# Ternary sums of six pairs in group 1, half sums and roundings a unit later, and a reordered start

## The chip, the core and the metric

The program runs on one core of one Trainium2 chip. Its time is the device time of one execution in microseconds. The kernel before took 1481.78 us (median of three runs, 1478.89 to 1482.83). One further execution was profiled; it took 1489.6 us, and its span from first to last instruction is 1487.8 us.

## The reference

A gated feed-forward block with ternary down weights. The batch has 64 sequences of 128 tokens with 512 features, the hidden size is 2048.

```python
def ref(x, cond, norm_w, up_w, down_w):
    scale = cond @ norm_w.T + 1.0
    ms = jnp.mean(x * x, axis=-1, keepdims=True)
    h = x * (scale[:, None, :] * jax.lax.rsqrt(ms + EPS))
    u = h @ up_w.T
    val, gate = jnp.split(u, 2, axis=-1)
    h = val * jax.nn.gelu(gate, approximate=False)
    # act_quant: round to 8 bits by the largest magnitude of each token
    # weight_quant: clip(round(w / mean|w|), -1, 1), scaled by mean|w|
    y = act_quant(h) @ weight_quant(down_w).T
    return y + x
```

## The kernel before

The 64 sequences are worked in 16 groups of four (512 tokens). A group has eight **units** of 256 hidden features each. In a unit TensorE makes seven products of 12 matmuls (`product`, L1393): the 2x2 block product with seven instead of eight multiplications (Strassen's scheme in Winograd's form), each operand split in a high and a low fp16 part. The order of a unit is V1, V2, T2, T3, T1, T4, G2. Of its seven weight blocks two stay in `wres`; five come from DRAM into one of two halves of `wwin` (`load_weights`, L395), for the next unit while one runs. ScalarE copies products out of PSUM (`copy_p1` L737, `copy_u2` L743, `copy_p7` L768), takes two gelus (L772, L780) and the magnitudes of the unit before (`magnitude`, L763). VectorE adds (L1015, L1020, L1025), multiplies values by gates (L1034, L1040), scales and rounds the group before (L1059, L1069) and keeps a running maximum (L1050).

The rounded hidden values of group g are multiplied by the ternary down weights one group later: `down(g)` is called after the units of group g+1, also as seven products. These need sums of the quantised blocks (GpSimd, `sum_quantised`, L639 to L645) and, once for all groups, sums of the ternary weights: four subtractions for each of eight pairs of row blocks (`sum_ternary`, L622, L625, L627, L630), made in group 2 behind the quantised sums of each unit. The second one (L625) overwrites a ternary block in place. Group 0 alone is multiplied plainly (`down_first`, L1532), from the unchanged ternary blocks, between the units of group 1 and group 2.

The same GpSimd queue, in strict order, also prepares the rows of the next group: `rms` (L526 to L532) behind ScalarE's squares; then, behind VectorE's `scale_tile` (L1008), `split_rows` (L565 to L575) and, behind ScalarE's copies (`high_rows` L698, `high_sums` L706), `split_sums` (L581). SyncE turns the results with DMA transposes into `hT` (`turn_first` L381, `turn_sums` L387); product T2 of the next group's first unit needs the second of them.

In group 0 the up weights are scaled, turned by TensorE, split and stored while the units of group 0 run (`row_scales`, `weight_high`, `weight_low`, `make_t`, `store_weights`). Their stages come by `load_stage` (L355); ScalarE sums the rows of a stage with `sum_rows` (L722).

The ternary weights are made in group 1. `sum_magnitudes` (L791) sums the magnitudes of four row sets on ScalarE, the last three halves at the end of group 0; VectorE folds them (L1281), TensorE spreads the sum (L1482), VectorE makes the mean (`weight_mean`). Then, in units 1, 2, 3 and 5, ScalarE rounds one row set (`add_round`, L800), VectorE clips it into `vb` in `tmpw` (`clip_down`, L1131, L1133) and SyncE turns it into `tern` (`turn_down`, L470).

At the start ScalarE issues the loads of `norm_w` and `cond`; SyncE loads the rows of group 0 and two stages. ScalarE takes the squares of rows 0, scales them, takes the squares of rows 1, sums the rows of stage 0, and scales rows 1 (L815). `scale_bd` (L1162) is stored to DRAM by SyncE, which waits for it before it issues the rows of group 1 and, behind them, stage 2.

Of the kernel before, what the change touches and what calls it, by code (L numbers as in the profile page):

```python
# [6 lines left out]
F16 = mybir.dt.float16  # L7
# [36 lines left out]
def bass_bitlinear_glu_kernel(  # L44
# [30 lines left out]
    with ExitStack() as ctx:  # L75
# [121 lines left out]
        xn_ready = sem("xn_ready")  # L197
# [154 lines left out]
        def _(sp):  # L352
# [63 lines left out]

            load_rows(xres[:, 0, :, :], 0, 0, x0_loaded[0])
# [48 lines left out]
            def turn_down(i):  # L466
                sp.wait_ge(vmin_ready, i + 1)
                t = ROUND_ORDER[i]
                dst = tern[:, :].rearrange("p (k d) -> p k d", k=NF)[:, :, t * P:(t + 1) * P]
                sp.dma_start_transpose(dst, vb).then_inc(down_turned, 16)  # L470
# [43 lines left out]
        def _(pool):  # L514
# [102 lines left out]
            def sum_ternary(k):  # L617

                if k == 0:
                    pool.wait_ge(down_turned, 16 * KD)  # L620
                    pool.wait_ge(down_ready, TG)
                pool.tensor_tensor(tern_t1(k), tern_block(k, 0, 1), tern_block(k, 0, 0),  # L622
                                   ALU.subtract).then_inc(tsum_ready, 1)
                pool.wait_ge(tsum_ready, 4 * k + 1)
                pool.tensor_tensor(tern_block(k, 0, 1), tern_block(k, 1, 1), tern_block(k, 0, 1),  # L625
                                   ALU.subtract).then_inc(tsum_ready, 1)
                pool.tensor_tensor(tern_t2(k), tern_block(k, 1, 1), tern_t1(k),  # L627
                                   ALU.subtract).then_inc(tsum_ready, 1)
                pool.wait_ge(tsum_ready, 4 * k + 3)
                pool.tensor_tensor(tern_t4(k), tern_block(k, 1, 0), tern_t2(k),  # L630
                                   ALU.subtract).then_inc(tsum_ready, 1)
# [15 lines left out]
            def group(g, first=False):  # L647

                for k in range(NU):
# [14 lines left out]
            prepare(2)  # L664
            group(2, True)
# [13 lines left out]
        def _(act):  # L679
# [122 lines left out]
            act.dma_start(nw, norm_w.rearrange("(k p) c -> p k c", p=P)).then_inc(nw_loaded, 16)  # L802
            act.dma_start(cnd, cond).then_inc(nw_loaded, 16)
            for p in range(2):
# [3 lines left out]
                if p == 1:  # L808
                    sum_rows(0, 0)
                    sum_rows(0, 1)  # L810
                act.wait_ge(rstd_ready, 2 * p + 2)
                for half in range(2):
                    w = xres[:, p, half, :]
                    at = 2 * p + half
                    act.activation(w, w, ACT.Copy, scale=rstd[:, at:at + 1]).then_inc(xn_ready, 1)  # L815
# [16 lines left out]
            weight_high(0, 0)  # L832
            act.wait_ge(hs_ready, TG)
            high_operand(A11)
            high_operand(A12)
            weight_high(0, 1)
            weight_high(0, 2)
            high_sum(S3)
            high_operand(A22)
            high_sum(S1)  # L840
            weight_high(0, 3)
            copy_p1(0, 0)
            weight_high(0, 4)
            high_sum(S2)
            sum_rows(1, 0)
            copy_p7(0, 0)
            weight_high(0, 5)
            sum_rows(1, 1)
            high_sum(S4)
            weight_high(0, 6)  # L850
# [33 lines left out]
            for c in range(2, NU):  # L884
# [42 lines left out]
                if c == 7:  # L927
                    sum_magnitudes(2, 1)
                    sum_magnitudes(3, 0)
                    sum_magnitudes(3, 1)  # L930
            magnitude(0, NU - 1)

            def group(g, more, rounding=False):

                for u in range(NU):
                    n = g * NU + u
                    copy_p1(n, u)
                    if u > 0:
# [6 lines left out]
                    copy_u2(n, u)  # L945
                    copy_p7(g, u)
                    if more:
# [7 lines left out]
                    if rounding and u in (1, 2, 3, 5):  # L955
                        add_round(min(u - 1, 3), 1)
# [22 lines left out]
        def _(dve):  # L979
# [146 lines left out]
            def clip_down(i):  # L1126

                dve.wait_ge(raw_magic, 2 * i + 2)
                if i > 0:
                    dve.wait_ge(down_turned, 16 * i)  # L1130
                dve.tensor_scalar(vb, raw[ROUND_ORDER[i]], ROUND, 1.0, ALU.subtract, ALU.min).then_inc(vb_ready, 1)  # L1131
                dve.wait_ge(vb_ready, i + 1)
                dve.tensor_scalar(vb, vb, -1.0, None, ALU.max).then_inc(vmin_ready, 1)  # L1133
# [18 lines left out]
                              ALU.bitwise_and).then_inc(sone_ready, 1)  # L1152
            dve.wait_ge(spow_mm, 1)
# [8 lines left out]
            dve.tensor_scalar(scale_bd, scale_bd, sinv[0:NBATCH, :], H_UP, ALU.mult,  # L1162
                              ALU.mult).then_inc(scale_ready, 1)
# [29 lines left out]
            dve.tensor_tensor(s3f, af[:, 0:2, 0:TH], af[:, 0:2, TH:NT], ALU.subtract).then_inc(s0_ready, 1)  # L1193
            dve.tensor_tensor(s1f, af[:, 0:2, TH:NT], af[:, 2:4, TH:NT], ALU.add).then_inc(s0_ready, 1)
            low_operand(A12)
            weight_low(0, 1)
            low_sum(S3)
            weight_low(0, 2)
            dve.wait_ge(s0_ready, 2)
            dve.tensor_tensor(s2f, s1f, af[:, 0:2, 0:TH], ALU.subtract).then_inc(s0_ready, 1)  # L1200
            weight_low(0, 3)
# [475 lines left out]
```

## Time and profile before

| | before |
|---|---|
| median of three runs | 1481.78 us |
| profiled execution | 1489.6 us, span 1487.8 us |
| TensorE busy | 1437.3 us (97%) |
| VectorE busy | 1089.1 us (73%) |
| GpSimd busy | 736.0 us (49%) |
| ScalarE busy | 707.8 us (48%) |
| chain that ended last | TensorE 83%, GpSimd 8%, issue 3%, others 2% each |

PE is TensorE, DVE VectorE, ACT ScalarE, POOL GpSimd, SP SyncE. A timeline row gives start, length, engine, line, operation, tiles and count, and in brackets how long the engine was idle before it and what ended that. Recorded matmul ends are modelled, so starts are compared here, not ends. The granted clock is a share of 2.4 GHz; 0.5 is 1.2 GHz.

### The profile page before, as it was taken

The numbers are of one execution on the slowest core, as the hardware profiler recorded it, in microseconds if no ns is written. First come the engines' busy times: TensorE is split into PE (matmuls) and PEld (weight loads), VectorE is DVE, ScalarE is ACT, GpSimd is POOL, SyncE is SP. The second block draws the span as 40 slices with busy tenths as digits, with TensorE's granted clock in tenths as the row PEclk, the third lists the DMA queues.
The fourth block names the chain that finished last, engine by engine and source line by source line (L and its number), as shares of the span: only waits on it lengthen the run. The fifth ranks groups of instructions, "written<-read, shape, count | busy, mean of one in ns | idle before, by whom it ended". The sixth has DMA issues, their size and how long they took to land.

```text
span 1487.8 us, 32909 instructions
## 1 busy us (share of the span) xinstructions
PE 1437.3 (97%) x12868; PEld 1268.1 (85%) x12868; DVE 1089.1 (73%) x1489; ACT 707.8 (48%) x1158; POOL 736.0 (49%) x876
## 2 busy tenths in 40 slices
PE   6888999998999999999999999999999999999997
PEld 5776887887888888888888888888888888888885
DVE  6776775875767778676777867677786767777666
ACT  6777553434535354453535445353544535354342
POOL 3684105783636446354645545464554546455340
PEclk9999999999999999999999999999999999999999
DMA  5477785646667556766656666765566666556523
GB/s 157 184 259 233 209 212 163 194 126 199 188 173 206 165 181 189 199 188 181 205 158 182 191 195 188 194 203 151 183 192 194 184 191 206 149 185 187 173 107 85
DMA packets 175574, 271.75 MB, mean 183 GB/s; under 512 B 125248, under 2 KB 125824, under 8 KB 158400
## 3 DMA queue, kind: packets, MB, share of 16 engines
q1 hardware_dynamic: 174816, 269.39, 61.3%
q8 instruction: 102, 1.67, 0.5%
q14 instruction: 48, 0.39, 0.1%
q10 hardware_dynamic: 608, 0.30, 0.1%
HBM read 212.63 MB, written 27.39 MB: 161 GB/s over the span
## 4 chain that ended last, share of the span: by engine, by line
PE 83%; POOL 8%; issue 3%; DVE 2%; DMA 2%; ACT 2%; SPq 0%; DVEq 0%; POOLq 0%; ACTq 0%
PE banks L1393 70%; PE banks L1543 11%; PE banks L1367 1%; POOL stage L539 1%; PE banks L1532 1%; DMA hT<-xs 1%; POOL tmpw L546 1%; DMA wwin<-ws_scratch 1%; POOL tmpw L556 1%; POOL xs L581 1%; POOL stage L550 1%; DVE h L1059 1%; POOL tmpw L553 1%; POOL ssum L565 0%; DMA xres<-in_x_dram 0%
## 5 line engine op out<-in xcount | busy, mean ns | idle before, releaser
L1393 PE MATMUL banks<-hT,wwin 128*128 128x256 f16 x7680 | 871.8, 274 | 26.0 <-ACT ta L737 8.6
L1393 PEld LDWEIGHTS banks<-hT,wwin 128*128 128x128 f16 x7680 | 751.5, 98 | 122.0 <-issue 8.6
L1393 PE MATMUL banks<-hT,wres 128*128 128x256 f16 x3072 | 358.2, 273 | 2.6 <-DVE wres L999 2.6
L1393 PEld LDWEIGHTS banks<-hT,wres 128*128 128x128 f16 x3072 | 300.7, 98 | 38.2 <-DVE hT L1175 2.3
L639 POOL TENSOR_TENSOR stage<-q 128x256 f16<-128x256 f16 x112 | 88.5, 790 | 388.8 <-DVE q L1069 388.8
L1020 DVE TENSOR_TENSOR tcd<-banks,tcd 128x512 f32<-128x512 f32 x128 | 88.1, 688 | 187.1 <-PE banks L1393 187.1
L1050 DVE TENSOR_TENSOR runmax<-tcd,runmax 128x1024 f32<-128x1024 f32 x112 | 155.9, 1392 | 70.1 <-ACT tcd L763 68.1
L772 ACT ACTIVATE tcd<-tcd,unscale 128x512 f32<-128x512 f32 x128 | 92.5, 722 | 136.5 <-DVE tcd L1020 136.5
L737 ACT COPY ta<-banks 128x512 f32<-128x512 f32 x128 | 75.1, 586 | 170.9 <-PE banks L1393 170.9
L1059 DVE TENSOR_TENSOR h<-h,banks 128x1024 f32<-128x1024 f32 x128 | 154.7, 1210 | 0.0
L780 ACT ACTIVATE tcd<-banks,unscale 128x512 f32<-128x512 f32 x128 | 88.1, 688 | 126.8 <-PE banks L1393 126.3
L763 ACT ACTIVATE tcd<-h 128x1024 f32<-128x1024 f32 x112 | 118.6, 1059 | 29.0 <-DVE h L1040 29.0
L743 ACT COPY tb<-banks 128x512 f32<-128x512 f32 x128 | 74.5, 582 | 108.2 <-PE banks L1393 108.2
L581 POOL TENSOR_TENSOR xs<-ssum,xs 128x512 f16<-128x512 f32 x60 | 68.8, 1168 | 114.3 <-ACT xs L706 114.3
L1034 DVE SCALAR_TENSOR_TENSOR h<-tb,unscale,tcd 128x512 f32<-128x512 f32 x128 | 108.0, 844 | 20.0 <-DVE tb L1025 2.9
L768 ACT COPY tcd<-banks 128x512 f32<-128x512 f32 x128 | 75.0, 586 | 99.9 <-PE banks L1393 88.9
L1040 DVE SCALAR_TENSOR_TENSOR h<-ta,unscale,tcd 128x512 f32<-128x512 f32 x128 | 112.7, 881 | 3.2 <-ACT tcd L780 1.2
L641 POOL TENSOR_TENSOR stage<-stage,q 128x256 f16<-128x256 f16 x112 | 101.0, 902 | 8.8
L1069 DVE TENSOR_SCALAR q<-h 128x1024 f16<-128x1024 f32 x120 | 89.9, 749 | 21.0 <-issue 20.8
L642 POOL TENSOR_TENSOR q<-q 128x256 f16<-128x256 f16 x112 | 104.1, 930 | 0.0
L1015 DVE TENSOR_TENSOR ta<-banks,ta 128x512 f32<-128x512 f32 x128 | 87.4, 683 | 21.2 <-ACT runmax L760 13.7
L1113 DVE SCALAR_TENSOR_TENSOR xres<-banks,ctok,xres 128x256 f32<-128x256 f32 x196 | 85.4, 476 | 21.0 <-PE banks L1543 20.4
(146 smaller groups left out, 1396.0 us busy)
## 6 DMA issues: line engine op xcount, KB each, us to landing
wwin<-ws_scratch SPq DMA_DIRECT2D x120, 1280.0 KB, 5.9
xres<-in_x_dram SPq DMA_DIRECT2D x68, 256.0 KB, 6.7
out_dram<-xres SPq DMA_DIRECT2D x128, 128.0 KB, 2.5
xin<-in_x_dram SPq DMA_DIRECT2D x60, 256.0 KB, 4.3
ws_scratch<-wwin SPq DMA_DIRECT2D x8, 1280.0 KB, 5.8
stage<-in_L_cond_up_w_dram SPq DMA_DIRECT2D x16, 512.0 KB, 4.9
sc<-scale_scratch SPq DMA_DIRECT2D x60, 128.0 KB, 4.4
q<-in_L_cond_down_w_dram SPq DMA_DIRECT2D x2, 1024.0 KB, 7.4
```

Of the source, the lines that this page charges most:

```text
L639: pool.tensor_tensor(q_sum(k, 0), q_block(k, 1, 0), q_block(k, 1, 1), ALU.add).then_inc(qsum_ready, 1)
L641: pool.tensor_tensor(q_sum(k, 1), q_sum(k, 0), q_block(k, 0, 0), ALU.subtract).then_inc(qsum_ready, 1)
L642: pool.tensor_tensor(q_block(k, 1, 0), q_block(k, 0, 0), q_block(k, 1, 0), ALU.subtract).then_inc(qsum_ready, 1)
L763: act.activation(dst, src, ACT.Abs).then_inc(abs_ready, 1)
L772: act.activation(tc, tc, ACT.Gelu, scale=unscale[:, u, 1:2]).then_inc(gelu2_ready, 1)
L1034: dve.scalar_tensor_tensor(out=h_half(u, 1), in0=two(tb[:, :]), scalar=unscale[:, u, 0:1], in1=two(tc), op0=ALU.mult, op1=ALU.mult).then_i ...
L1040: dve.scalar_tensor_tensor(out=h_half(u, 0), in0=two(ta[:, u % 2, :]), scalar=unscale[:, u, 0:1], in1=two(td), op0=ALU.mult, op1=ALU.mult) ...
L1050: dve.tensor_tensor(rm, tcd[:, :, :], rm, ALU.max).then_inc(maxstep, 1)
L1059: dve.tensor_tensor(two(h_pair(u)), two(h_pair(u)), stat_ps.unsqueeze(1).to_broadcast([P, 2, NT]), ALU.mult).then_inc(hscaled, 1)
L1069: dve.tensor_scalar(dst[:, 2 * u * NT:(2 * u + 2) * NT], h_pair(u), ROUND, ROUND, ALU.add, ALU.subtract).then_inc(q_ready, 1)
L1393: last = pe.matmul(ps[:, jj * TH:(jj + 1) * TH], wtile(u, w, w_part, jj, k), hT[:, par, a, a_part, k, :], start=fresh and first, stop=jj = ...
L1543: last = pe.matmul(ps[:, p * TH:(p + 1) * TH], rows(k)[:, p * P:(p + 1) * P], weights(k), start=fresh and p == 0 and k == 0, stop=p == 1 a ...
```

## The change

Five edits. **Ternary sums:** `sum_ternary(k)` keeps three of its four subtractions; the one that overwrites a ternary block is now `sum_third`. Pairs 0 to 5 get their three right after `prepare(2)`, ahead of group 2; pairs 6 and 7 in units 4 and 5 of group 2; `sum_third(k)` stays in unit k of group 2. **Half sums:** the last three `sum_magnitudes` go from the end of group 0 into units 0 and 1 of group 1; fold, spread and mean move to units 1 and 2. **Roundings:** in units 2, 3, 4, 5 in place of 1, 2, 3, 5, with `turn_down` a unit later, the reload of one row set behind unit 1's weights, and the residual rows in unit 6 in place of 2. **Start:** `norm_w` at the head of SyncE's queue; both squares, then rows 0 scaled, then the row sums; rows 1 scaled on VectorE; `scale_bd` much later on VectorE. **First unit:** high and low parts of weights and operands in another order.

```diff
-        ROUND_ORDER = (2, 3, 1, 0)
+        ROUND_ORDER = (2, 1, 3, 0)
+        vb_home = [vb, vb, vb, stage_flat[:, 0:FF // 2].bitcast(F16)]
...
+            sp.dma_start(nw, norm_w.rearrange("(k p) c -> p k c", p=P)).then_inc(nw_loaded, 16)
             load_rows(xres[:, 0, :, :], 0, 0, x0_loaded[0])
...
-            sp.wait_ge(wT_ready, 7 * NU)
-            sp.dma_start(raw[0], downw_t[0]).then_inc(raw_loaded, 16)
             for u in range(NU):
                 load_weights(NU + u, u)
-                if u in (2, 3, 4):
-                    turn_down(u - 2)
-                if u == 2:
-                    load_residual(0, 0)
-                    load_residual(0, 1)
+                if u == 1:
+                    sp.wait_ge(wT_ready, 7 * NU)
+                    sp.dma_start(raw[0], downw_t[0]).then_inc(raw_loaded, 16)
+                if u in (3, 4, 5):
+                    turn_down(u - 3)
...
                 if u == 6:
                     turn_down(3)
+                    load_residual(0, 0)
+                    load_residual(0, 1)
...
-            def sum_ternary(k):
+            def sum_ternary(k, made):
                 if k == 0:
                     pool.wait_ge(down_turned, 16 * KD)
-                    pool.wait_ge(down_ready, TG)
...
+            def sum_third(k, made):
+                if k == 0:
+                    pool.wait_ge(down_ready, TG)
+                pool.wait_ge(tsum_ready, made)
+                pool.tensor_tensor(tern_block(k, 0, 1), tern_block(k, 1, 1), tern_block(k, 0, 1),
                                    ALU.subtract).then_inc(tsum_ready, 1)
...
+                    if first and k in (4, 5):
+                        sum_ternary(k + 2, 22 + 4 * (k - 4))
                     if first:
-                        sum_ternary(k)
+                        sum_third(k, (18, 19, 20, 21, 25, 29, 30, 31)[k])
...
             prepare(2)
+            for k in range(NU - 2):
+                sum_ternary(k, 3 * k)
             group(2, True)
...
-            act.dma_start(nw, norm_w.rearrange("(k p) c -> p k c", p=P)).then_inc(nw_loaded, 16)
             act.dma_start(cnd, cond).then_inc(nw_loaded, 16)
             for p in range(2):
                 act.wait_ge(x0_loaded[p], 32)
                 for half in range(2):
                     square(2 * p + half, 2 * p + half, xres[:, p, half, :])
-                if p == 1:
-                    sum_rows(0, 0)
-                    sum_rows(0, 1)
...
+            sum_rows(0, 0)
+            sum_rows(0, 1)
...
-                if c == 7:
-                    sum_magnitudes(2, 1)
-                    sum_magnitudes(3, 0)
-                    sum_magnitudes(3, 1)
-            magnitude(0, NU - 1)
...
                     copy_p1(n, u)
+                    if rounding and u == 0:
+                        magnitude(0, NU - 1)
...
                     copy_u2(n, u)
+                    if rounding and u == 1:
+                        sum_magnitudes(3, 1)
                     copy_p7(g, u)
+                    if rounding and u == 0:
+                        sum_magnitudes(2, 1)
...
-                    if rounding and u in (1, 2, 3, 5):
-                        add_round(min(u - 1, 3), 0)
+                    if rounding and u in (2, 3, 4, 5):
+                        add_round(u - 2, 0)
                     gelu2(n, u)
+                    if rounding and u == 0:
+                        sum_magnitudes(3, 0)
...
+            dve.wait_ge(rstd_ready, 4)
+            for half in range(2):
+                w = xres[:, 1, half, :]
+                dve.tensor_scalar(w, w, rstd[:, 2 + half:3 + half], None, ALU.mult).then_inc(xn1_ready, 1)
...
+            weight_low(0, 0)
             dve.wait_ge(hs_ready, TG)
             low_operand(A11)
-            weight_low(0, 0)
+            weight_low(0, 1)
+            low_operand(A12)
...
             low_sum(S2)
-            weight_low(0, 4)
+            dve.tensor_scalar(scale_bd, scale_bd, sinv[0:NBATCH, :], H_UP, ALU.mult,
+                              ALU.mult).then_inc(scale_ready, 1)
             value1(0, 0)
...
+                if u == 2:
+                    weight_mean()
...
-                if u == 0:
-                    weight_mean()
+                if u == 1:
+                    dve.wait_ge(asum_ready, 2 * KD)
+                    dve.tensor_reduce(asum1[:, :], asum[:, :], AX_X, ALU.add).then_inc(asum1_ready, 1)
                 glu2(n, u)
-                if u in (1, 2, 3, 5):
-                    clip_down(min(u - 1, 3))
+                if u in (2, 3, 4, 5):
+                    clip_down(u - 2)
...
+                if special and u == 1:
+                    pe.wait_ge(asum1_ready, 1)
+                    pe.matmul(down_ps[0][:, 0:1], ones[:, :], asum1[:, :], start=True,
+                              stop=True).then_inc(wsum_ready, 1)
```

## Rows read from the trace of the kernel before

**Rows 1.** PE's waits, 128 to 345 us: line, releaser, total, times, longest.

```profile
PE banks L1393 <- ACT ta L737: 4.5, 2, 3.1
PE banks L1393 <- DVE tcd L1020: 3.1, 2, 2.8
PE banks L1393 <- DMA wwin<-ws_scratch: 2.9, 1, 2.9
PE banks L1393 <- ACT tb L743: 1.5, 2, 0.8
```

**Rows 2.** PE's timeline, last units of group 3 and start of group 4.

```profile
393.85 2.78 PE L1393 MATMUL banks<-hT,wres 128*128 128x256 f16 x24
...
403.02 2.78 PE L1393 MATMUL banks<-hT,wres 128*128 128x256 f16 x24
...
425.32 0.93 PE L1393 MATMUL banks<-hT,wres 128*128 128x256 f16 x7
```

**Rows 3.** PE's timeline, unit 7 of group 2 to unit 1 of group 3.

```profile
306.92 2.78 PE L1393 MATMUL banks<-hT,wres 128*128 128x256 f16 x24
...
317.73 1.48 PE L1393 MATMUL banks<-hT,wwin 128*128 128x256 f16 x12 [2.79 <-DVE tcd L1020]
...
332.15 2.78 PE L1393 MATMUL banks<-hT,wres 128*128 128x256 f16 x24
339.77 8.39 PE L1393 MATMUL banks<-hT,wwin 128*128 128x256 f16 x60 [4.84 <-DMA hT<-xs]
348.00 2.24 PE L1393 MATMUL banks<-hT,wres 128*128 128x256 f16 x19
```

**Rows 4.** Timelines of DVE and POOL in the same stretch.

```profile
314.85 2.22 DVE L1008 SCALAR_TENSOR_TENSOR xin<-xin,rstd,sc 128x512 f32<-128x512 f32 x2 [2.60 <-POOL rstd L532]
...
321.96 1.79 POOL L565 TENSOR_TENSOR ssum<-xin 128x256 f32<-128x256 f32 x1
```

**Rows 5.** POOL: its first quantised sum (timeline), and one ternary line (by tile).

```profile
244.58 0.67 POOL L639 TENSOR_TENSOR stage<-q 128x256 f16<-128x256 f16 x1 [9.29 <-DVE q L1069]
...
L622 POOL TENSOR_TENSOR tmpw<-tern x8: 657/666/1111, 247.2 to 318.2; 128x256 f16<-128x256 f16 x8
```

**Rows 6.** First unit of group 1: PE's and SP's timelines; the transpose's time to landing.

```profile
146.27 2.72 PE L1393 MATMUL banks<-hT,wwin 128*128 128x256 f16 x12 [3.13 <-ACT ta L737]
...
135.04 6.16 SPq L387 DMA_TRANSPOSE hT<-xs  x1
...
DMA to landing us min/median/max: 9.9/9.9/9.9
```

**Rows 7.** Windows: us, busy (x) of PE, PEld, DVE, ACT, POOL, granted clock, DMA.

```profile
75.70:82.00 6.30, 5.70 (x52) 5.05 (x53) 4.70 (x6) 4.07 (x8) 6.14 (x5) 1.00 0.64 269
...
145.40:152.20 6.80, 5.93 (x29) 4.53 (x29) 3.80 (x8) 1.31 (x3) 0.00 (x0) 0.50 0.95 344
```

**Rows 8.** SP: weight loads (timeline, page, one landing); `turn_down` (by line, landing).

```profile
200.88 4.55 SPq L395 DMA_DIRECT2D wwin<-ws_scratch  x2
...
wwin<-ws_scratch SPq DMA_DIRECT2D x120, 1280.0 KB, 5.9
...
DMA to landing us min/median/max: 7.5/7.5/7.5
...
L470 SPq DMA_TRANSPOSE tern<-tmpw x4: 3042/4662/5682, 169.5 to 207.7; - x4
...
DMA to landing us min/median/max: 4.9/6.7/7.6
```

**Rows 9.** The start: timelines of SP and ACT.

```profile
14.79 0.52 SPq L422 DMA_DIRECT2D scale_scratch<-h  x1
...
17.08 1.27 SPq L359 DMA_DIRECT2D xin<-in_x_dram  x2
...
37.61 1.06 ACT L722 ACTIVATE tern<-stage 128x1024 bf16<-128x1024 f32 x1
...
40.43 0.69 ACT L780 ACTIVATE tcd<-banks,unscale 128x512 f32<-128x512 f32 x1 [1.67 <-PE banks L1393]
```

More of the change, by code:

```diff
@@ L196, in bass_bitlinear_glu_kernel @@
         rstd_ready = sem("rstd_ready")
-        xn_ready = sem("xn_ready")
+        xn0_ready = sem("xn0_ready")
+        xn1_ready = sem("xn1_ready")
         a_ready = sem("a_ready")
@@ L807, in _ @@
                     square(2 * p + half, 2 * p + half, xres[:, p, half, :])
-                if p == 1:
-                    sum_rows(0, 0)
-                    sum_rows(0, 1)
[L811 to L815, printed above, removed]
+            act.wait_ge(rstd_ready, 2)
+            for half in range(2):
+                w = xres[:, 0, half, :]
+                act.activation(w, w, ACT.Copy, scale=rstd[:, half:half + 1]).then_inc(xn0_ready, 1)
+            sum_rows(0, 0)
+            sum_rows(0, 1)
             act.wait_ge(winv_ready, 1)
@@ L832, in _ @@
             weight_high(0, 0)
+            weight_high(0, 1)
             act.wait_ge(hs_ready, TG)
@@ L835, in _ @@
             high_operand(A12)
-            weight_high(0, 1)
             weight_high(0, 2)
+            weight_high(0, 3)
             high_sum(S3)
-            high_operand(A22)
+            copy_p1(0, 0)
             high_sum(S1)
-            weight_high(0, 3)
-            copy_p1(0, 0)
             weight_high(0, 4)
             high_sum(S2)
+            high_operand(A22)
             sum_rows(1, 0)
+            weight_high(0, 5)
             copy_p7(0, 0)
-            weight_high(0, 5)
             sum_rows(1, 1)
+            weight_high(0, 6)
             high_sum(S4)
-            weight_high(0, 6)
             output_scale(0)
@@ L951, in group @@
                             high_rows(g + 1, 1)
-                    if rounding and u in (1, 2, 3, 5):
-                        add_round(min(u - 1, 3), 0)
+                    if rounding and u in (2, 3, 4, 5):
+                        add_round(u - 2, 0)
                     gelu2(n, u)
-                    if rounding and u in (1, 2, 3, 5):
-                        add_round(min(u - 1, 3), 1)
+                    if rounding and u == 0:
+                        sum_magnitudes(3, 0)
+                    if rounding and u in (2, 3, 4, 5):
+                        add_round(u - 2, 1)
                     gelu1(g, u)
@@ L1128, in clip_down @@
                 dve.wait_ge(raw_magic, 2 * i + 2)
[L1129 removed]
+                if i in (1, 2):
                     dve.wait_ge(down_turned, 16 * i)
[L1131 removed]
+                dst = vb_home[i]
+                dve.tensor_scalar(dst, raw[ROUND_ORDER[i]], ROUND, 1.0, ALU.subtract, ALU.min).then_inc(vb_ready, 1)
                 dve.wait_ge(vb_ready, i + 1)
[L1133 removed]
+                dve.tensor_scalar(dst, dst, -1.0, None, ALU.max).then_inc(vmin_ready, 1)
             dve.wait_ge(nwT_ready, KD + 1)
@@ L1152, in _ @@
                               ALU.bitwise_and).then_inc(sone_ready, 1)
+            dve.wait_ge(rstd_ready, 4)
+            for half in range(2):
+                w = xres[:, 1, half, :]
+                dve.tensor_scalar(w, w, rstd[:, 2 + half:3 + half], None, ALU.mult).then_inc(xn1_ready, 1)
             dve.wait_ge(spow_mm, 1)
@@ L1479, in unit @@
                     seventh()
-                    if special and u == 0:
-                        pe.wait_ge(asum1_ready, 1)
-                        pe.matmul(down_ps[0][:, 0:1], ones[:, :], asum1[:, :], start=True,
-                                  stop=True).then_inc(wsum_ready, 1)
                     turn_behind(3)
@@ L1584, in turn_x @@
             def turn_x(m):
-                pe.wait_ge(xn_ready, m + 1)
+                if m < 2:
+                    pe.wait_ge(xn0_ready, m + 1)
+                else:
+                    pe.wait_ge(xn1_ready, m - 1)
                 for k in range(KD):
```

20 lines of the change are left out of this document (7 added, 13 removed).

## The prediction, made before the changed kernel ran

> **What bounds the kernel now.** The page comes first: TensorE is busy for 97% of the span and carries 83% of the chain that ended last, so an edit pays only where TensorE stands still or runs at the lower clock. The list of its waits shows where that is between 128 and 345 us: four causes with 12.0 us [rows 1], and 4.84 us for a transpose [rows 3]. After 348 us the starts of the units repeat to 0.01 us. A unit takes 403.02 - 393.85 = 9.17 us, and the last unit of a group with the down product behind it 425.32 - 403.02 = 22.30 us [rows 2]. These are my yardsticks; the later groups keep them (one unit is 1 us longer), and no edit touches those. What can be won lies before 348 us: in the start, in group 1, and at the end of group 2.
>
> **Ternary sums, group 2.** From unit 7 of group 2 to the next group TensorE needs 332.15 - 306.92 = 25.23 us, 2.93 over the yardstick; the next unit 348.00 - 332.15 = 15.85, 6.68 over [rows 3]. That is 9.61 us. Both come from GpSimd's queue. VectorE stood still for 2.60 us for `rstd`, then scaled the rows, and TensorE's G2 waited 2.79 us behind it. GpSimd began `split_rows` only at 321.96, and the second of the two transposes behind it landed so late that T2 started at 339.77 instead of about 334.8 [rows 3, 4]. Of those 6.68 us, 4.84 are standstill and the rest the lower clock behind it.
>
> The change takes from group 2 eighteen of its 32 ternary subtractions. One takes 0.666 us in the median and up to 1.11 next to VectorE's work [rows 5]: 12 to 20 us, on a queue that had fallen about 9 us behind (321.96 against the about 313 at which the rows would be ready without the 2.60 us wait). I lay out the new queue with four quantised sums at 3.8 us (2.65 bare) and 0.86 for a subtraction, which is what these cost on the average in units 3 to 7. It is free at 288 us, does units 4 and 5 with three extra subtractions each (to 296 and 303.5), ends unit 6 at 308, and `rms` at 309.4. VectorE asks for it at 312.25. The 2.60 us wait is gone with 2.8 to spare. `split_rows` starts near 314.7, the first transpose leaves near 318.4, the second lands near 330; T2, itself 2.9 us earlier, wants it at about 332. So both stalls go, and what is late next is nothing within 1.8 us. **Gain 9.6 us** (bounds 6.5, if GpSimd stays 2 us later than I laid out, and 9.8).
>
> The eighteen go where GpSimd waited 9.29 us for the first rounded block, from 235.3 on [rows 5]. At 0.67 to 0.75 each they take 12.6 to 14 us, so they end near 249, and unit 0's quantised sums start 4.5 us late. These are done at 252.3, before the next block is there at 254.0. Nobody waits for them; cost 0. The cover is the unit-long wait for the next block; without it the 4.5 us would run down to `rms` of unit 2. They wait for the fourth transposed row set, which landed at 207.7 + 7.6 = 215.3 [rows 8] and will land near 220.
>
> At this place the SBUF page of the Trainium skill ("SBUF — State Buffer", SBUF: two separate sides) says that GpSimd and VectorE take one port pair as an exclusive lock for a whole instruction. The stretch from 0.666 to 1.11 us agrees [rows 5]. By that rule the units 4 and 5 of group 2, with eight subtractions and sums each, are the tight ones; my 3.8 and 0.86 us already hold the stretch, and the sum stands without the rule.
>
> **Half sums, first unit of group 1.** T2 of unit 0 started at 146.27 after 3.13 us of standstill, released by ScalarE's copy, which stood behind three half sums [rows 6]. They leave that place; two of the three go to places where ScalarE waits for TensorE anyway. But the copy is not alone: T2 also needs the transposed sums, issued at 135.04 and landed 9.9 us later, at 144.9 [rows 6]. So the transpose takes the copy's place, and 1.3 us of the 3.13 are won, not all. The clock then matters. It was at 1.2 GHz from 145.4 to 152.2 [rows 7], in which TensorE did in 6 us what takes 3.05 at 2.4 GHz: 2.9 us lost. The new standstill is 1.8 us. One of 2.1 us, before 75.7, was followed by full clock [rows 7]; those of 2.9, 3.1 and 4.8 us were followed by the lower one. I take it that the clock holds. **Gain 4.2 us** (bounds 1.3 and 4.2).
>
> **Fold, mean, roundings.** The spreading matmul moves from unit 0 to 1 (0 net) and waits for a fold that VectorE reaches as G2 ends: +0.2. In unit 1 the half sum stands between two copies that T1 and T4 want; the unit loses 0.7 us on ScalarE now [rows 1], and I get 0.35 + 0.35 after: 0. Without the first clip, VectorE is 1.9 us earlier in unit 2 and its 0.3 us stall goes [rows 1], also with the mean's 0.45 us put in: -0.3. The clip that comes into unit 4 delays unit 5 by 0.3. Unit 3 keeps its 0.8. Sum **+0.2**.
>
> **SyncE's queue in group 1.** The load of unit 6's weights leaves at 200.88 and not when unit 4 ends (195.75), since it stands behind a transpose and the next rows; T2 of unit 6 waits 2.9 us for it, with a fall of the clock [rows 1, 8]. Nothing of what stands before it changes, so this stall stays. Behind it there is now the third `turn_down`. A load with such a transpose 2.6 us behind it took 7.5 us, against 5.9 in the median [rows 8]: between 0 and +1.6 us. I take 0, since transfers of this queue landed in the order of their issue throughout. On the DMA page of the Trainium skill ("DMA: Bandwidth & Descriptors", Queues, rings and completion order) descriptors of a ring are consumed in ring order, which gives 0 as well; by the row it would be +1.6. The residual rows go from one idle place to another, and the reload no longer stands ahead of unit 1's weights. Both 0.
>
> **Start.** `norm_w` first and both squares ahead of the row sums let `winv` and the first product come 1.1 to 1.9 us sooner, and the reordered first unit keeps 1.2 to 1.6 at its end. Against that stands one queue: `scale_bd` moves from 14.3 us to about 28.5 on VectorE. Behind it SyncE has the store (landed 2.3 us after 14.79), four row loads (2.6 us) and then stage 2 [rows 9]. Stage 2, issued at 30.78 now, would leave at 33.7 and land near 39.0. ScalarE took it up at 37.61 and had 1.67 us of slack up to its next gelu at 40.43 [rows 9]. It ends its sum at 40.2, so about 0.2 us of the gain survives. **Gain 0.2** (bounds -1.5 and +1.6).
>
> **Sum.** 9.6 + 4.2 - 0.2 + 0 + 0.2 = 13.8 us. The profiled execution took 1489.6, so 1475.8 under the profiler. It stands 7.8 us above the median, and some of the stalls may be smaller without the profiler; I take off 0.5 us for that: 1481.8 - 13.3 = **1468.5**.
>
> **Rivals.** *The clock falls all the same in unit 0* (1.8 us of standstill is near the 2.1 that passed): 2.9 us less gained, 1471.4. Chance 0.25. *Stage 2 comes later than 39 us*, each microsecond goes to TensorE: 1.5 to 3 us less, about 1470.5. Chance 0.12. *GpSimd stays the bound of group 2*, since the stretched operations cost more than 0.86: VectorE still waits, the second transpose lands late with a fall of the clock: half the 9.6 stays, 1473 to 1476. Chance 0.10. *The change doesn't do what it says*: the eighteen start late, because `tern` comes late, and group 2 is as before: only 4 us, 1477.8. Chance 0.04. *Slower than before*: the fourth transposed set. It stands in SyncE's queue behind the third and the weights of unit 7, and the issue of one such transpose took up to 5.7 us [rows 8]. `down_first` waits for it, and starts at about 224 in the new kernel. From a landing there on each microsecond is TensorE's, and past 235 the eighteen sums find less of their gap; the 13.8 us are used up, and the kernel slower, from a landing at about 237. It landed at 215.3, and I expect 220. Chance 0.02, near 1486. The rest, 0.02, is an unforeseen wait of some 5 us, 1474 to 1479.
>
> **How the numbers follow.** The forecast has 0.45. Its own bounds give 1466 to 1471; the range takes in the clock, the late stage and most of the third rival: 1464.5 to 1475.5. Faster by over 0.3% (under 1477.3, about what a measurement of this kernel can tell from no change) 0.92, within 0.3% 0.06, slower 0.02.
>
> **What would show it.** Right: units 7 and 0 around the end of group 2 at 22.3 and 9.2 us, no GpSimd idle of 9 us before its first quantised sum, T2 of group 1's unit 0 released by the transpose after 1.8 us at full clock, unit 6 of group 1 still at 13.7 us. Wrong: VectorE waiting for `rstd` in group 2, ScalarE idle before its sum of stage 2 by over 3 us, or a wait of the down product for `tern`.

## The result, and the profile after

The changed kernel takes 1475.58 us in the median of 20 runs (1472.80 to 1480.88); the kernel before, on the same chip and in turn with it, took 1480.51 (20 runs, 1478.04 to 1486.06). The ratio is 0.9966 with a 95% interval of 0.9957 to 0.9975: 5.0 us faster (4.9 between the medians). The prediction said 1468.5, in a range of 1464.5 to 1475.5, and 13.3 us gained. The direction was right, the size was less than half, and the time lies just above the range.

The profiled execution of the changed kernel took 1475.45 us with a span of 1473.6. That is 14.2 us less than the profiled execution of before, nearly what the sum in the prediction came to (13.8). So the profiles and the timed runs disagree by 9 us on one and the same change, and most of the work below is about that.

These are stretches of TensorE's work in the two profiled executions, in us: where group 1 starts, and the lengths of units, each the difference between the first matmuls of two units:

| stretch | before | after | forecast of the difference |
|---|---|---|---|
| start of group 1 | 140.36 | 143.67 | -0.2 |
| unit 0 of group 1 | 16.36 | 11.49 | -4.2 |
| units 1 to 5 | 48.20 | 47.86 | +0.2 |
| unit 6 | 13.73 | 10.66 | 0 |
| unit 7 of group 2 to unit 1 of group 3 | 41.08 | 31.90 | -9.6 |

PE's waits after the change, 128 to 345 us, in the columns of [rows 1]:

```profile
PE banks L1410 <- ACT ta L748: 1.8, 1, 1.8
PE banks L1410 <- DMA wwin<-ws_scratch: 1.3, 1, 1.3
PE banks L1410 <- DMA hT<-xs: 1.3, 1, 1.3
PE banks L1410 <- ACT tb L754: 1.1, 2, 0.6
PE banks L1410 <- ACT tcd L779: 0.6, 1, 0.6
PE banks L1410 <- DVE tcd L1031: 0.3, 1, 0.3
```

The 3.1 us for VectorE's `tcd` are down to 0.3, and the 4.84 us for the transpose of [rows 3] have left this list. Its 1.3 us for `hT<-xs` are another place, the first unit of group 1. There and at the end of group 2, PE's timeline after:

```profile
143.67 2.78 PE L1410 MATMUL banks<-hT,wres 128*128 128x256 f16 x24
147.72 1.48 PE L1410 MATMUL banks<-hT,wwin 128*128 128x256 f16 x12 [1.27 <-DMA hT<-xs]
...
155.16 2.78 PE L1410 MATMUL banks<-hT,wres 128*128 128x256 f16 x24
...
301.72 2.78 PE L1410 MATMUL banks<-hT,wres 128*128 128x256 f16 x24
...
310.03 1.48 PE L1410 MATMUL banks<-hT,wwin 128*128 128x256 f16 x12 [0.28 <-DVE tcd L1031]
...
324.45 2.78 PE L1410 MATMUL banks<-hT,wres 128*128 128x256 f16 x24
327.07 6.71 PE L1410 MATMUL banks<-hT,wwin 128*128 128x256 f16 x60
333.62 2.78 PE L1410 MATMUL banks<-hT,wres 128*128 128x256 f16 x24
```

The first two rows answer to [rows 6]: the transpose has taken the copy's place as what T2 waits for, with 1.27 us, and twelve matmuls behind it take 1.48 us, which is full clock, where [rows 6] have 2.72. The last three rows answer to [rows 3]: the unit at 324.45 is 9.17 us long and no gap stands in it. GpSimd's timeline shows why:

```profile
230.01 0.67 POOL L623 TENSOR_TENSOR tmpw<-tern 128x256 f16<-128x256 f16 x1
...
242.52 0.67 POOL L629 TENSOR_TENSOR stage<-tern,tsum 128x256 f16<-128x256 f16 x1
243.15 0.67 POOL L646 TENSOR_TENSOR stage<-q 128x256 f16<-128x256 f16 x1
...
309.86 0.73 POOL L567 TENSOR_TENSOR ssum<-xin 128x256 f32<-128x256 f32 x1
```

The eighteen subtractions run from 230.0 to 243.2. They fill the gap of 9.29 us that [rows 5] showed and go past it: the first quantised sum starts 5.62 us behind the start of group 2 (237.53), where it started 2.08 behind it (242.50) before. `split_rows` begins at 309.86, 8.1 us behind the start of unit 7; before it began at 321.96 [rows 4], 15.0 us behind it.

What got worse is the start. SP's timeline after (store of the scales, stage 2) comes first, with the landing of the latter. ScalarE's and PE's timelines after follow, and last the row of before that answers to PE's at 58.58:

```profile
28.59 0.50 SPq L424 DMA_DIRECT2D scale_scratch<-h  x1
...
33.48 1.10 SPq L356 DMA_DIRECT2D stage<-in_L_cond_up_w_dram  x2
...
DMA to landing us min/median/max: 5.5/6.2/6.9
```

```profile
41.06 1.06 ACT L733 ACTIVATE tern<-stage 128x1024 bf16<-128x1024 f32 x1 [5.59 <-DMA stage<-in_L_cond_up_w_dram]
...
47.02 2.74 PE L1410 MATMUL banks<-hT,wwin 128*128 128x256 f16 x12 [2.27 <-DVE wwin L1010]
...
58.58 1.47 PE L1410 MATMUL banks<-hT,wres 128*128 128x256 f16 x12
```

```profile
55.60 1.47 PE L1393 MATMUL banks<-hT,wres 128*128 128x256 f16 x12
```

ScalarE stands still for 5.59 us before its sum of stage 2, which [rows 9] had at 37.61 without a wait. Behind it TensorE waits 2.27 us and then does twelve matmuls in 2.74 us, at the lower clock. Unit 2 of group 0 starts at 58.58, against 55.60 before.

### The profile page after: what moved, and what is told of

The parts are those of the page before. It is cut to its first block, busy times and chain, and to the rows that moved or that the text cites. A ratio compares the mean times of both kernels' runs of the same rounds, so it can differ in the third digit from the quotient of the medians.

```text
span 1473.6 us, 32908 instructions
## 1 busy us (share of the span) xinstructions
PE 1430.6 (97%) x12868; PEld 1264.1 (86%) x12868; DVE 1090.8 (74%) x1491; ACT 706.0 (48%) x1156; POOL 736.6 (50%) x876
## 4 chain that ended last, share of the span: by engine, by line
PE 86%; POOL 5%; issue 3%; DVE 2%; DMA 2%; ACT 1%; SPq 0%; DVEq 0%; POOLq 0%; ACTq 0%
PE banks L1410 72%; PE banks L1560 11%; PE banks L1384 1%; POOL stage L541 1%; PE banks L1549 1%; DMA hT<-xs 1%; POOL tmpw L558 1%; POOL tmpw L548 1%; POOL stage L552 1%; POOL tmpw L555 1%; DMA wwin<-ws_scratch 1%; DVE h L1070 1%; POOL xs L583 0%; DMA xres<-in_x_dram 0%; SPq L360 0%
```

## The experiments

All of them stand against the kernel before, run on the same chip in between: its median was 1480.32 us (17 runs) for the first four, 1480.65 (23 runs) for the next four. The last four were one execution each, with one more of the kernel before, which took 1483.97 us. Each of these three batches had a chip of its own. Microseconds won or lost are differences of medians; the ratios, which have the intervals, can differ from them by up to 0.13%, or 1.9 us, and where this matters both are given. "The part" below means: **T**, the ternary sums moved from group 2 ahead of it; **R**, half sums, roundings, mean and fold of group 1; **S**, the start (norm weights, squares, the place of `scale_bd`). The three make up the change.

**The kernel before once more**, unchanged.

> The kernel before, unchanged, to see what its executions have in common. The profiled execution of it on which the forecast rests took 1489.6 us, the median of 20 is 1480.5. Theory A (that execution had more of the lower clock and longer stalls than the kernel has as a rule): a further profiled execution spans 1478 to 1482 us, with less than the 17 us at 1.2 GHz and less than the 16.8 us of standstill between 128 and 345 us, above all at the end of group 2. Theory B (it was typical, and the changed kernel loses something that its profile does not show): the further execution again shows 2.8 and 4.8 us of standstill at the end of group 2, 2.9 us in unit 6 of group 1, and four falls of the clock.

1480.87 us (11 runs), ratio 0.9996 (0.9986 to 1.0006); the profiled execution took 1485.45, the longest of its list. Its end of group 2:

```profile
302.79 2.78 PE L1393 MATMUL banks<-hT,wres 128*128 128x256 f16 x24
...
313.95 1.48 PE L1393 MATMUL banks<-hT,wwin 128*128 128x256 f16 x12 [3.13 <-DVE tcd L1020]
328.37 2.78 PE L1393 MATMUL banks<-hT,wres 128*128 128x256 f16 x24
335.91 8.39 PE L1393 MATMUL banks<-hT,wwin 128*128 128x256 f16 x60 [4.76 <-DMA hT<-xs]
344.14 1.04 PE L1393 MATMUL banks<-hT,wres 128*128 128x256 f16 x8
```

344.14 - 302.79 = 41.35 us, 9.9 over the yardsticks (31.47), much as in [rows 3]. Both profiled executions have the stalls at the end of group 2 in full, so at that place theory B held. Elsewhere they differ. In the first unit of group 1 the same stall was followed by full clock here, and the unit took 13.64 us and not 16.36:

```profile
146.64 1.47 PE L1393 MATMUL banks<-hT,wwin 128*128 128x256 f16 x12 [3.12 <-ACT ta L737]
```

**T alone.** The moved `sum_ternary` and its helpers on the kernel before, nothing else.

> The ternary part alone: eighteen subtractions ahead of group 2, six in units 4 and 5, the in-place one in its unit; start, half sums and roundings as before. Theory A: in the typical execution the two stalls at the end of group 2 cost less than the 9.6 us of the forecast, so the time falls by 4 to 7 us. Theory B: it falls by the full 9 to 10 us. Both: no unit of group 2 over 9.4 us, and 22.3 to 22.8 us from its unit 7 to group 3.

1476.00 us (6 runs), ratio 0.9964 (0.9951 to 0.9977): 4.3 us won (5.3 by the ratio), not 9.6. Its profile has 22.72 and 9.17 us at the end of group 2: both stalls are gone. So the part does what it should, and yet is worth less than half of what the profile of before shows there.

**T and R, without S.**

> The change without its start: norm_w, squares, row sums, rows 1 and scale_bd as in the kernel before, the first unit in the old order; ternary sums, half sums and roundings as changed. In the changed kernel's profile ScalarE waited 5.59 us for stage 2, up to 41.06, and unit 0 of group 1 began 3.3 us later than before (143.67 against 140.36). Theory L (the start part loses what it was forecast to win): this kernel is 2.5 to 4 us faster than the changed one, so 7.5 to 9 us faster than before. Rival (the later stage is made up for by the end of group 0 in most executions): within 1 us of the changed kernel.

1472.25 us (6 runs), ratio 0.9952 (0.9938 to 0.9965): 8.1 us won, 3.1 more than the whole change by the two differences. R is worth 1476.00 - 1472.25 = 3.75 us, against a forecast of 4.0; but by the ratios it is 1.8, and with both intervals anything from -1 to 4.6 us, so the timed runs alone don't show it. In its profile T2 of group 1's first unit waits 1.74 us for the transpose and runs on at full clock. The start part seems to lose time: 3.1 us by the medians, 2.1 by the ratios (-0.3 to 4.5).

**The whole change with the early store.** One statement back at its old place:

```diff
@@ ahead of the first low parts
             dve.tensor_scalar(flat, flat, sinv[:, :], H_UP, ...)
+            dve.tensor_scalar(scale_bd, scale_bd, sinv[0:NBATCH, :], H_UP, ...)
@@ behind low_sum(S2)
-            dve.tensor_scalar(scale_bd, scale_bd, sinv[0:NBATCH, :], H_UP, ...)
```

> The changed kernel with scale_bd scaled at its old place on VectorE, right behind the small scales at the start, and all else as changed. Theory L: stage 2 leaves SyncE near 29 us again, ScalarE does not wait for it, the gain of the start (1.2 to 1.9 us at the end of the first unit) appears, and the kernel is 3.5 to 5 us faster than the changed one and 1 to 2 us faster than the change without its start. Rival (it is the order of weights and operands, not the store, that costs the start): no more than 1 us faster than the changed kernel.

1472.02 us (5 runs), ratio 0.9941 (0.9928 to 0.9954): 3.6 us less than the change as it is (3.7 by the ratios, 1.4 to 6.0). Its timelines, SP's and ScalarE's:

```profile
14.58 0.50 SPq L424 DMA_DIRECT2D scale_scratch<-h  x1
...
27.68 0.89 SPq L356 DMA_DIRECT2D stage<-in_L_cond_up_w_dram  x2
...
35.87 1.06 ACT L733 ACTIVATE tern<-stage 128x1024 bf16<-128x1024 f32 x1
```

The store leaves 14 us earlier, stage 2 leaves 5.8 us earlier, and the 5.59 us wait is gone. Group 1 begins at 138.22, against 143.67 in the changed kernel. That settles the start: the loss is the place of `scale_bd` and what stands behind its store in SyncE's queue. The other half of the expectation, 1 to 2 us faster than without the start part, was not met in the timed runs (0.2 us, inside the noise). In the profiles it shows in part: group 1 starts at 138.0 to 139.4 in the four with the early store, and at 139.3 to 140.7 in the nine with the old start.

**The early store without T.** The kernel just shown with its ternary part undone.

> The early-store kernel with the ternary part undone: all 32 subtractions in group 2 again; start, half sums and roundings as in it. The profiles show 9.6 and 9.9 us over the yardstick at the end of group 2 of the kernel before and 0.4 us without this work there, yet the ternary part alone took only 4.3 us off the median. Theory P (in timed executions GpSimd's lateness there is smaller than in profiled ones): timed, this kernel is 4 to 5 us slower than the early-store one, about 1476.5; in its profile the end of group 2 again shows 9 to 10 us. Rival Q (the part does save 9.6 us and costs 5 elsewhere, as in group 1, where it must wait for the turned weights): timed and profiled, it is 4 to 5 us slower, and its profile shows other units shorter than in the early-store kernel.

1475.99 us (12 runs), ratio 0.9968 (0.9953 to 0.9982). T is worth 1475.99 - 1472.02 = 4.0 us on this base too (by the ratios 4.0, 1.1 to 6.9), so it isn't a matter of what else was changed. The rival that the part saves 9.6 us and costs 5 elsewhere has no support: from the start of group 1 to unit 7 the two profiles take 73.45 us with T and 73.20 without. That the profile would again show 9 to 10 us was not met, and this brought the first hint of why: the end of group 2 took 26.85 + 10.14 = 36.99 us, only 5.5 over the yardsticks, with the clock low behind the first stall and a second stall of 0.80 us.

**More work for GpSimd in group 2.** The kernel before with one further subtraction for each of the eight pairs (then with three), into a tile that nobody reads:

```diff
                 pool.tensor_tensor(tern_t4(k), tern_block(k, 1, 0), tern_t2(k), ...)
+                for r in range(1):
+                    if k + r > 0:
+                        pool.wait_ge(spare_made, k + r)
+                    pool.tensor_tensor(spare[:, :], tern_block(k, 1, 0), tern_block(k, 0, 0),
+                                       ALU.subtract).then_inc(spare_made, 1)
```

> The kernel before with one more 128x256 subtraction on GpSimd per unit of group 2 (eight, into a tile that nobody reads). Theory P with a lower price of each GpSimd operation when not profiled: in the profile the end of group 2 grows by 4 to 5 us (five or six of them late, 0.8 us each), in the timed executions by under 3.5. Rival P2 (the same price, but less lateness by a constant, so a later onset): both grow by 4 to 5 us.

> As the kernel with eight, but three per unit (24). From eight to 24 every added operation is on the late queue: in the profile 16 x 0.8 = 13 us more. Theory P with a lower price: timed 16 x 0.65 = 10.5 us or less. Rival P2: timed 13 us too, and the line through both doses, drawn back to none, meets the kernel before.

With eight: 1483.77 us (10 runs), ratio 1.0017 (1.0004 to 1.0030), 3.1 us slower (2.5 by the ratio). With twenty-four: 1498.22 us (4 runs), ratio 1.0106 (1.0082 to 1.0130), 17.6 us slower (15.7 by the ratio). PE's first stall at the end of group 2, with eight and with twenty-four:

```profile
314.80 2.74 PE L1400 MATMUL banks<-hT,wwin 128*128 128x256 f16 x12 [5.33 <-DVE tcd L1027]
```

```profile
324.06 2.74 PE L1400 MATMUL banks<-hT,wwin 128*128 128x256 f16 x12 [12.48 <-DVE tcd L1027]
```

From eight to twenty-four the timed runs lose 14.4 us, or 0.90 each for sixteen operations (0.82 by the ratios, 0.57 to 1.08). In the two profiles unit 7 and the unit behind the down product take 39.95 and 52.16 us together, or 0.76 each. So nothing shows an operation on GpSimd to be cheaper in the timed runs than under the profiler, which speaks against that theory; the interval alone doesn't exclude it. But the price is not the same everywhere: the first eight extra cost 0.4 each, and the eighteen that were moved away brought 0.24 each. What was taken away exceeded the lateness. This pointed to a lateness that is itself smaller in most executions than in the first two profiles.

**The rows of the next group loaded later.** The early-store kernel with one load moved behind the weights that TensorE waits for:

```diff
             for u in range(NU):
                 load_weights(NU + u, u)
+                if u == 5:
+                    load_x(2, 1)
...
                 if u == 4:
                     turn_sums(2, 0, 0)
-                    load_x(2, 1)
```

> The early-store kernel with the load of rows (2, 1) moved on SyncE from unit 4 to unit 5 of group 1, behind the weight load of that unit. So this weight load no longer stands behind four row loads (2.5 us) and can land before unit 6's T2 needs it. In the profiles this unit lasted 13.7 us (before), 10.7 (changed), 13.6 (early store) against 9.17. Theory: it comes to 9.2 to 9.5, timed 1.5 to 3.5 us faster than the early-store kernel. Rival: the rows then come late for ScalarE's squares in unit 6, and the time stays.

1470.53 us (6 runs), ratio 0.9929 (0.9910 to 0.9948): 10.1 us faster than before and 5 us faster than the change, the lowest median here. Unit 6 of group 1, in the profile of the early store and in this one:

```profile
203.72 8.11 PE L1410 MATMUL banks<-hT,wwin 128*128 128x256 f16 x60 [2.90 <-DMA wwin<-ws_scratch]
```

```profile
205.08 4.10 PE L1411 MATMUL banks<-hT,wwin 128*128 128x256 f16 x36 [0.90 <-ACT tb L755]
```

The wait for the weights is gone and what is late next is a copy, by 0.90 us. The unit takes 10.24 us instead of 13.63, and not the 9.2 to 9.5 of the expectation. Most of this difference is not the edit's: with the load at its old place the unit took from 10.35 to 14.74 us in thirteen profiles, and the early store's was one of the long ones. In all thirteen TensorE waited for the weights, for 0.23 to 3.73 us, and only here it did not. The timed difference to the early store is 1.5 us (1.8 by the ratios, -1.6 to 5.2), so the timed runs don't tell the two kernels apart.

**Four more profiles for the course at the end of group 2.** The kernel before three times, and the early store without T once more, each once.

> The kernel before, once more, for its profile at the end of group 2 alone. The question is why the ternary part is worth 4.3 us timed where the profiled executions show 9.4 to 9.9 us there. In the two profiled executions so far TensorE stood 2.8 and 3.1 us for the candidate's halves without the clock falling, and then 4.8 us for the second transpose with the clock falling behind it: 9.9 us above the yardsticks. Without the ternary part and with the early start it fell behind the first stall, the unit then ran 1.7 us longer, and the second stall was 0.8 us: 5.5 us. Theory of two courses: the kernel before takes either course, and the timed executions mostly the short one; then at least one of three looks shows a low clock behind the first stall, a second stall under 1.5 us and 4.5 to 6 us in all, and its time is some 4 us below that of the others. Theory of a fixed stall: every look shows 9 to 10 us there, and the timed 4.3 us has another cause.

> As the look before. Two courses: 4.5 to 6 us above the yardsticks in some looks and 9 to 10 in others, with the first transpose of the second pair landing 3.7 us behind its issue in the short course and about 5 us in the long one. Fixed stall: 9 to 10 us in this one too.

> As the look before. Two courses: of the five profiled executions of this kernel then at least one is short. Fixed stall: all five are long.

> The kernel with the early store and without the ternary part, once more, for its profile. Two courses: it can show either course, 5.5 us above the yardsticks as in its first look or 9 to 10. Fixed by the kernel: 5.5 us again, since the earlier start would then be what decides it.

The first of them (a) took 1480.83 us. Its end of group 2, and the granted clock behind the first stall and behind the second (columns as in [rows 7]):

```profile
300.84 2.78 PE L1393 MATMUL banks<-hT,wres 128*128 128x256 f16 x24
...
311.99 2.74 PE L1393 MATMUL banks<-hT,wwin 128*128 128x256 f16 x12 [3.12 <-DVE tcd L1020]
328.04 2.78 PE L1393 MATMUL banks<-hT,wres 128*128 128x256 f16 x24
331.44 6.72 PE L1393 MATMUL banks<-hT,wwin 128*128 128x256 f16 x60 [0.62 <-DMA hT<-xs]
338.00 2.78 PE L1393 MATMUL banks<-hT,wres 128*128 128x256 f16 x24
```

```profile
311.60:314.90 3.30, 2.91 (x14) 2.09 (x15) 1.68 (x3) 1.52 (x4) 3.22 (x5) 0.50 0.00 0
331.40:334.80 3.40, 3.36 (x31) 3.02 (x32) 0.15 (x1) 1.04 (x2) 1.42 (x3) 1.00 1.02 272
```

The same two windows of the kernel before in its second profile (the first experiment):

```profile
313.95:317.35 3.40, 3.40 (x32) 3.05 (x33) 2.07 (x4) 2.06 (x5) 3.32 (x4) 1.00 0.00 0
336.50:339.80 3.30, 3.30 (x18) 2.38 (x16) 0.00 (x0) 0.59 (x1) 0.00 (x0) 0.50 1.01 280
```

It is one kernel, with a first stall of the same length to 0.01 us (3.12 and 3.13). In one execution the clock fell behind it, in the other it held and fell behind the second stall. The two transposes (L381 and L387, SP's timelines), in a and in the second profile of before:

```profile
320.35 1.47 SPq L381 DMA_TRANSPOSE hT<-xs  x1
...
327.12 1.87 SPq L387 DMA_TRANSPOSE hT<-xs  x1
```

```profile
322.92 1.47 SPq L381 DMA_TRANSPOSE hT<-xs  x1
...
331.60 1.76 SPq L387 DMA_TRANSPOSE hT<-xs  x1
```

The profiles of the two kernels without T together, worked out from the units' starts, the stalls and the landing of the first of the two transposes:

| kernel | execution, us | first stall | clock behind it | transpose lands after | second stall | both units, us |
|---|---|---|---|---|---|---|
| before, [rows 3] | 1489.6 | 2.79 | 1.00 | 5.1 | 4.84 | 41.08 |
| before, again | 1485.45 | 3.13 | 1.00 | 5.1 | 4.76 | 41.35 |
| before, a | 1480.83 | 3.12 | 0.50 | 3.7 | 0.62 | 37.16 |
| before, b | 1478.98 | 2.78 | 0.50 | 3.7 | 0.58 | 36.81 |
| before, c | 1481.05 | 3.15 | 0.50 | 3.7 | 0.56 | 37.16 |
| early store, no T | 1478.87 | 2.79 | 0.50 | 3.7 | 0.80 | 36.99 |
| the same, again | 1480.99 | 3.14 | 1.00 | 5.2 | 4.87 | 41.46 |

There are two courses, and both kernels without T can take either. The expectation that at least one of the three would be short is met by all three, and the fixed stall falls with them; that the early start decides the course falls with the last row. The three short executions of before lie within 1.7 us of its timed median in the other batches, the two long ones 4.9 and 9.1 us above it. The time of an execution doesn't give its course away, though: in the last two rows the long one is only 2.1 us above the short one, since unit 6 of group 1 took 10.72 us in it and 13.38 in the short one.

## Why the prediction was wrong, point by point

**The step that failed: "some of the stalls may be smaller without the profiler; I take off 0.5 us for that".** The sum was made against one execution 7.8 us above the median shown, and nearly all of it was then carried to the median. That execution had taken the long course, which put 4 us into the end of group 2 that three of the five profiles of this kernel don't have. The **term that was mis-sized** by it is the ternary one: 9.6 us forecast, 4.3 measured alone and 4.0 on the early store. From the long course to 31.90 us it is 9.2 to 9.5, from the short one 4.9 to 5.3 (the interval of T alone, 3.4 to 7.3 us, holds the short and not the long). That the timed executions mostly take the short course is worked out from this and from the times in the table; a timed execution shows no rows, so it isn't seen directly. The first profile was long in two more places. It is 8.8 us above a, and three stretches make that up (small differences elsewhere go both ways): 3.9 at the end of group 2, 2.9 in unit 6 of group 1 and 2.7 in the first unit of group 1.

How the two courses part can be followed in two profiles of before, from the start of unit 7 (302.79 in the long, 300.84 in the short). The low clock makes the short one's unit 7 and down product 1.6 us longer (27.20 against 25.58), so TensorE asks for the operands later. Its first transpose leaves 0.6 us earlier and lands 1.4 sooner, and the second leaves 0.5 sooner behind that. 1.6 + 0.6 + 1.4 + 0.5 = 4.1 us, which is what its second stall is shorter by (0.62 against 4.76). Only the 1.6 is the clock's own; what makes the transposes earlier is open. Each course pays one fall of the clock, worth 1.7 us (8.39 against 6.72 us for sixty matmuls). In the short one it delays TensorE in a stretch that would otherwise end in standing still for the transpose.

**Ternary sums, the mechanism: right.** Both stalls went (0.28 us are left of the first), GpSimd's work began in the gap and overran it by 3.5 us (4.5 forecast), and nobody waited for it. The queue as laid out was close too: the forecast `split_rows` near 314.7, on the times of the kernel before, is 7.8 us behind the start of unit 7, and it began 8.1 us behind it.

**Half sums and first unit of group 1: the mechanism right, the size again taken from a long execution.** The transpose took the copy's place with 1.27 us of standstill (1.8 forecast), and the clock held, as in all six profiles with R, so the rival in which the clock falls did not come. The forecast of 4.2 us counted 2.9 for a fall of the clock behind the old stall. The unit was 4.87 us shorter than in the first profile. But that stall, 3.12 or 3.13 us in all eight profiles with the old half sums, was followed by full clock in two of them. The unit took 13.64 us there and 14.83 to 16.36 in the six others, against 11.49 to 11.96 with R: a gain of 1.7 to 4.9 us by the execution. The rows that the prediction went by, the lower clock behind 2.9, 3.1 and 4.8 us and full clock behind 2.1, thus were no rule; it also left out the 2.79 us of [rows 3], which full clock followed. R, which holds the folds and roundings too, is 3.75 us by the medians and 1.8 by the ratios, too coarse to say more. The units 1 to 5 gained 0.3 us where 0.2 was to be lost.

**The start: the second step that failed, by over 3 us and outside its bounds.** Forecast -0.2 (bounds -1.6 to +1.5), measured +3.1 for the whole part by leaving it out, +3.6 for the place of `scale_bd` in it, and +3.3 at the start of group 1 in the first two profiles. The chain was named in the prediction, with the queue's order right and the issue of stage 2 nearly so (33.7 forecast, 33.48 measured). What failed was "would leave at 33.7 and land near 39.0": it landed at about 41.0. The prediction has 5.3 us from issue to landing (39.0 - 33.7). In the kernel before the two halves of this stage took 3.9 and 4.7 us, with the four loads of rows some 11 us ahead of them; here they took 5.5 and 6.9, right behind these loads. That the loads are the cause is likely and was not tried by itself. ScalarE, with its other work earlier, was there at 35.5, and behind TensorE's standstill of 2.27 us came the lower clock. This is the second rival, priced at 1.5 to 3 us.

**Unit 6 of group 1: "this stall stays" is right of the wait, and not of its size.** The wait for the weights was there in every profile with the load at its old place. But the unit took 13.73 us in the first profile of before, then 12.18, 10.81, 10.40 and 10.40, and 10.66 after the change; with T alone it was 14.74, with the early store 13.63. It differs by 3.3 us within one kernel, so the 3.1 us between the first two profiles can't be put down to the change.

**How the misses add up.** By the medians T is -4.3, R -3.75 and S +3.1 us, by the ratios -5.3, -1.8 and +2.1; each was measured as a step from one kernel to the next, so that the three give the whole -5 by construction and prove nothing by their sum. Against the forecast of 13.3 the medians say: T 5.3 us too much, the start 3.3, the rest 0.25, less the 0.5 taken off. An account that could have failed is that by the profiles, b of before against the changed kernel: start of group 1 +4.3, unit 0 of it -3.5, units 1 to 5 -0.3, unit 6 +0.3, end of group 2 -4.9, together -4.1 (the executions are 3.5 us apart; single late units of the later groups differ too). The first profile of before hid the loss at the start behind gains that were not there in most of the profiles.

That the forecast's sum and the difference of the first two profiled executions both came out near 14 us is thus luck, and no support for the steps: +3.3 at the start instead of -0.2 was made good by -3.1 in unit 6, where nothing was forecast.

## What to carry to other kernels

Before a gain is worked out from one profiled execution, see how far that execution stands above the median. If it stands far above, profile the kernel a few times more and take each stall with its range over those profiles, as the time of one of them doesn't say which stalls it had. A statement that issues nothing itself can hold a whole queue: here one multiplication of VectorE, moved past the low parts, delayed a store, and with it every load queued behind that. Where a stall has two causes in a row, taking work away pays only down to the lateness; more than that is spare.

## What was not expected of the hardware

The clock after a standstill isn't a function of the standstill. Behind 2.79 us it was 1.00 in the kernel before [rows 3], and 0.50 behind 2.78 us at the same place in b. Behind the 3.12 us in the first unit of group 1 it held in a and fell in b. Behind one of 2.09 us in group 0 it was 1.00 in the kernel before (from 75.65) and in b (from 74.80), but 0.50 with the early store (from 73.60). The Trainium skill ("TensorE: Matmul & The Clock Gate", Part 1: The HAM clock gate) says that the window in which the chip looks at the activity is free-running and doesn't begin with the kernel, so that runs of one kernel differ. The traces agree: at the end of group 2 it was 1.00 in three executions and 0.50 in four. For the forecast it means that a fall is to be priced by a chance, and that a fall in one place can save a stall in the next.

One and the same transpose, with the same weight load 1.5 us behind it, landed after 3.7 us in four traces of the table and after 5.1 to 5.2 in three; 4.6 with the twenty-four extra subtractions. The long landings in the table are those with full clock behind the first stall. Full clock alone doesn't make them long: in the changed kernel, which kept it, this transpose landed after 3.7 us. What does wasn't tried and stays open.
